# Expert layers whose first block of each expert has a fixed place

**Profile.** One profiled execution on the slowest core, in us unless ns is written; L12 is line 12 of the kernel. 1 busy time (PEld: TensorE's weight loads), 2 busy tenths in 40 slices (PEclk: granted clock), 3 DMA queues, 4 the chain that ended last, 5 costly groups with the idle time before them and its releaser, 6 DMA issues. The chain is left out here.

```text
span 1898.0 us, 22737 instructions
## 1 busy us (share of the span) xinstructions
PE 1133.0 (60%) x5644; PEld 714.0 (38%) x5644; DVE 1111.0 (59%) x1872; ACT 473.8 (25%) x881; POOL 613.8 (32%) x646
## 2 busy tenths in 40 slices
PE   5325547994085952552697704798566568749641
PEld 2202125773044720111454503576443134537530
DVE  5759974441554548999885694312457458364324
ACT  2143311221012542320211101332123146313210
POOL 0016613445531104652100082134403212125454
PEclk8669977997587976995898857899878689859985
DMA  6023329993207021411000011245301520188762
GB/s 214 1 92 133 133 67 272 316 313 104 77 24 111 3 92 45 153 68 66 1 0 1 1 15 29 90 138 150 92 5 33 71 33 3 63 254 254 224 183 87
DMA packets 139800, 190.28 MB, mean 100 GB/s; under 512 B 34800, under 2 KB 103554, under 8 KB 139084
## 3 DMA queue, kind: packets, MB, share of 16 engines
q1 hardware_dynamic: 106956, 139.76, 25.7%
q0 software_dynamic: 12608, 31.26, 5.9%
q10 hardware_dynamic: 20160, 18.36, 2.9%
HBM read 140.97 MB, written 35.45 MB: 93 GB/s over the span
## 5 line engine op out<-in xcount | busy, mean ns | idle before, releaser
L462 PE MATMUL psum<-l1s_conv_out,w_ident 128*128 128x512 f32 x128 | 65.0, 632 | 83.5 <-DVE l1s_conv_out L559 83.5
L1539 DVE TENSOR_REDUCE l3x_neg<-psum 128x2 f32<-128x512 f32 x128 | 80.9, 684 | 56.9 <-PE psum L1411 56.9
L462 PE MATMUL psum<-l0s_conv_out,w_ident 128*128 128x512 f32 x128 | 65.5, 637 | 81.3 <-DVE l0s_conv_out L559 81.3
L160 POOL TENSOR_SCALAR rstd<-moments 128x4 f32<-128x4 f32 x24 | 6.5, 272 | 319.9 <-DVE moments L143 319.9
L172 PE MATMUL psum<-w_ident,h 128*128 128x128 f32 x144 | 32.1, 415 | 120.7 <-DVE h L150 120.7
L1514 ACT ACTIVATE l3x_work<-psum 128x512 f32<-128x512 f32 x128 | 72.4, 598 | 83.0 <-PE psum L1433 82.7
L982 PE MATMUL psum<-l0f_w_in,l0f_xT 128*128 (+1 forms) x224 | 78.8, 475 | 14.6 <-ACT l0f_xT L1025 14.5
L428 POOL TENSOR_TENSOR l0s_xpad<-l0s_du,l0s_bc 128x1024 f32<-128x1024 f32 x32 | 75.3, 2354 | 32.5 <-DVE psum L555 32.3
L428 POOL TENSOR_TENSOR l1s_xpad<-l1s_du,l1s_bc 128x1024 f32<-128x1024 f32 x32 | 75.3, 2354 | 32.5 <-DVE psum L555 32.3
L982 PE MATMUL psum<-l3f_w_in,l3f_xT 128*128 (+1 forms) x256 | 60.0, 360 | 40.3 <-issue 19.5
L877 POOL DMA_INDIRECT l3f_x<-l3f_h_rows,l3f_token_now x64 | 61.7, 964 | 61.2 <-PE psum L973 46.8
(11 more groups left out here) (643 smaller groups left out, 3234.8 us busy)
## 6 DMA issues: line engine op xcount, KB each, us to landing
l0f_w_in<-in_l0f_w_in SPq DMA_DIRECT2D x56, 352.0 KB
l0s_bc<-l0s_scratch SPq DMA_DIRECT2D x16, 1024.0 KB, 5.1
l1s_bc<-l1s_scratch SPq DMA_DIRECT2D x16, 1024.0 KB, 5.3
l3f_w_in<-in_l3f_w_in SPq DMA_DIRECT2D x64, 192.0 KB
l0f_w_down<-in_l0f_w_down SPq DMA_DIRECT2D x56, 176.0 KB
l2f_w_in<-in_l2f_w_in SPq DMA_DIRECT2D x24, 352.0 KB
l3f_y_rows<-h SPq DMA_DIRECT2D x16, 512.0 KB, 7.2
l3f_y_rows<-l3f_y ACTq DMA_DIRECT2D x64, 128.0 KB
```

Source lines behind the costliest of these rows:

```text
L160: m.pool_order.link(pool, nc.gpsimd.tensor_scalar(m.rstd[:, 0, tiles], m.moments[:, tiles, 1], EPS, None, ALU.add))
L462: ins = nc.tensor.matmul(m.pair(2 + c)[:, cols], lhsT=m.ident[:], rhs=rhs[:, cols], start=start, stop=stop, skip_group_check=True)
L1539: ins = nc.vector.tensor_reduce(self.neg[k % 2][:, :, hl], bank[:, 0:self.keys].rearrange("p (q k) -> p q k", q=self.maxima), AX_X, ALU.ma ...
```

**Starting point.**

| what | number |
|---|---|
| median of three runs | 1904.66 us |
| the profiled execution, its time | 1899.87 us |
| its span | 1898.0 us |
| mean granted clock of TensorE | 0.815 |
| PE, DVE, POOL busy | 60%, 59%, 32% of the span |
| l0f_: first token gather, last token gather, first result gather, last addition begins | 298.6, 433.0, 435.6, 517.9 us |
| l2f_: first token gather, last token gather, first result gather | 1298.8, 1339.2, 1356.6 us |
| l3f_: lists of owners, first token gather, last token gather, last addition begins | 1676.1, 1693.6, 1823.7, 1886.5 us |

**Computes.**

```python
# l3f_: 64 experts, 4 per token, inner width 96 (l0f_: 16 experts, 6 per token, width 176;
#       l2f_: 8 experts, 2 per token, width 176, and a shared expert of width 704)
router_probs = softmax(x @ gate_weight.T)
top_v, top_i = top_k(router_probs, K)
top_v = top_v / max(top_v.sum(-1), 1e-12)
combine = zeros((T, E)).at[arange(T)[:, None], top_i].add(top_v)
def body(acc, expert):
    w1, w2, we = expert
    gate, up = split(x @ w1.T, 2, axis=-1)
    h = silu(gate) * up @ w2.T
    return acc + h * we[:, None]
```

**Modification.** Block b of the first E blocks now always belongs to expert b, whether or not it has tokens; the second and later blocks of all experts follow behind them, by list. So SyncE fetches the weights of the first `min(E, ahead)` blocks at the stage's start, ahead of the router's result; after those it fills, and then fetches up to block OWN without a list. The number of groups that is known beforehand, FEWEST, rises with E (8 to 16 in l3f_, 4 to 5 in l2f_, 12 as before in l0f_), and there are fewer fills by as much. The store of the normalized rows goes from SyncE's queue to ScalarE's. VectorE computes slots by two terms, and no longer the last block of each choice; TensorE's turn of those is gone. GpSimd starts the result gathers when all result blocks are stored, and goes tile by tile, the K choices of a tile one after the other.

```diff
-    FEWEST = K * T // P // GROUP
+    OWN = E if E <= ahead else E - GROUP
+    RUNNING = max(OWN, ahead)
+    FEWEST = max(K * T // P, E, RUNNING + GROUP) // GROUP
...
-            sp.wait_ge(m.h_ready, TILES * (n + 1))
-            sp.dma_start(h_rows.rearrange("(t p) d -> p t d", p=P), m.h[:]).then_inc(h_stored, 16)
-
-            with sp.Fori(FEWEST, GROUPS) as i:
-                sp.dma_start(y_groups[bass.ds(i, 1)].rearrange("o b p d -> p (o b) d"),
-                             m.h[:, 0:GROUP, :]).then_inc(filled, 16)
-            groups = group_count(sp)
-
-            def step(base, s, first, last):
-                e = sp.value_load(owners[0:1, bass.ds(base + s, 1)], min_val=0, max_val=E - 1)
+
+            def fetch(base, s, first, e):
...
+            def owned(base, s, first):
+                fetch(base, s, first, sp.value_load(owners[0:1, bass.ds(base + s, 1)], min_val=0, max_val=E - 1))
+
+            for b in range(min(OWN, ahead)):
+                fetch(b // GROUP * GROUP, b % GROUP, True, b)
+            sp.wait_ge(m.h_ready, TILES * (n + 1))
+            with sp.Fori(FEWEST, GROUPS) as i:
+                sp.dma_start(y_groups[bass.ds(i, 1)].rearrange("o b p d -> p (o b) d"),
+                             m.h[:, 0:GROUP, :]).then_inc(filled, 16)
+            for b in range(ahead, OWN):
+                fetch(b // GROUP * GROUP, b % GROUP, False, b)
+            groups = group_count(sp)
+            for b in range(OWN, ahead):
+                owned(b // GROUP * GROUP, b % GROUP, True)
+            with sp.Fori(RUNNING // GROUP, groups) as i:
                 for s in range(GROUP):
-                    step(i * GROUP, s, False, False)
+                    owned(i * GROUP, s, False)
...
-            pool.wait_ge(last_ready, 1)
-            pool.sem_inc(may_gather, 1)
-            for c in range(K):
-
-                if c < K - 1:
-                    last = pool.value_load(last_block[0:1, c:c + 1], min_val=0, max_val=BLOCKS - 1)
-                for s in range(GROUP):
-                    pool.wait_ge(y_stored[s], ((last + GROUP - s) >> 2 if c < K - 1 else groups) * 16 + 16)
-                    pool.sem_inc(may_gather, 1)
-                for t in range(TILES):
-                    q = c * TILES + t
-                    if q >= BACKS:
-                        pool.wait_ge(accumulated, q - BACKS + 1)
...
+            for s in range(GROUP):
+                pool.wait_ge(y_stored[s], groups * 16 + 16)
+                pool.sem_inc(may_gather, 1)
+            for q in range(K * TILES):
+                t, c = divmod(q, K)
+                if q >= BACKS:
+                    pool.wait_ge(accumulated, q - BACKS + 1)
...
+            act.wait_ge(m.h_ready, TILES * (n + 1))
+            act.dma_start(h_rows.rearrange("(t p) d -> p t d", p=P), m.h[:]).then_inc(h_stored, 16)
...
-            o.link(dve, nc.vector.tensor_tensor_scan(ends[:], blocks[:], blocks[:], 0.0, ALU.add, ALU.max))
+            o.link(dve, nc.vector.tensor_tensor_scan(ends[:], blocks[:], blocks[:], float(E), ALU.add, ALU.max))
...
-            o.link(dve, nc.vector.tensor_scalar(starts[:], starts[:], float(P), None, ALU.mult))
-            o.link(dve, nc.vector.tensor_tensor(slots[:], rank.rearrange("p (t e) -> p t e", e=E),
-                                                starts[:].unsqueeze(1).to_broadcast([P, TILES, E]), ALU.add))
+
+            o.link(dve, nc.vector.tensor_tensor(starts[:], starts[:], iota[:, 0:E], ALU.subtract))
+            o.link(dve, nc.vector.tensor_scalar(starts[:], starts[:], 1.0, float(P), ALU.subtract, ALU.mult))
+            ranks = rank.rearrange("p (t e) -> p t e", e=E)
+            o.mark(nc.vector.tensor_tensor(slots[:], ranks, first_slots[:].unsqueeze(1).to_broadcast([P, TILES, E]), ALU.add))
+            o.link(dve, nc.vector.scalar_tensor_tensor(out=picked[0][:], in0=ranks, scalar=float(P - 1),
+                                                       in1=starts[:].unsqueeze(1).to_broadcast([P, TILES, E]),
+                                                       op0=ALU.is_gt, op1=ALU.mult))
+            o.link(dve, nc.vector.tensor_tensor(slots[:], slots[:], picked[0][:], ALU.add))
             pick(slots, slot)
```

More of the change, by code:

```diff
@@ L665, in experts @@
     slot_index = sb(tag + "slot_index", [P, K, TILES], U32)
+    own = sb(tag + "own", [P, 1])
+    first_slots = sb(tag + "first_slots", [P, E])
     owner, groups_f = sb(tag + "owner", [P, 1]), sb(tag + "groups_f", [P, 1])
@@ L669, in experts @@
     more_turns = sb(tag + "more_turns", [1, 1], I32)
-    latest = sb(tag + "latest", [P, K])
-    last_block = sb(tag + "last_block", [1, K], I32)
     counting = sb(tag + "counting", [P, P, TILES], F16)
@@ L708, in experts @@
     table = bank(4)[:, 0:BLOCKS]
-    latest_rows = m.psum[0:1, 5 * 512:5 * 512 + K * P]
     xT_ps = [bank(i)[:, 0:D].rearrange("p (k t) -> p k t", t=P) for i in (0, 1)]
@@ L717, in experts @@
      in_done, silu_done, gate_done, g_turned, gT_ready, down_done, y_ready, filled, may_gather, may_load,
-     accumulated, latest_ready, latest_turned, last_ready) = (
+     accumulated) = (
         sem(s) for s in ("logits", "less_max", "exps", "shared", "goes", "counted", "owner", "owners_filled",
@@ L721, in experts @@
                          "xT", "in_done", "silu", "gate", "g_turned", "gT", "down_done", "y", "filled",
-                         "may_gather", "may_load", "accumulated", "latest", "latest_turned", "last"))
+                         "may_gather", "may_load", "accumulated"))
     in_loaded, down_loaded, y_stored = (
@@ L842, in step @@
                         loaded[s], 16)
-            for g in range(ahead // GROUP):
+            def owned(base, s, first):
[12 more added lines that the diff above has]
+            with sp.Fori(RUNNING // GROUP, groups) as i:
                 for s in range(GROUP):
-                    step(g * GROUP, s, True, False)
-            with sp.Fori(ahead // GROUP, groups) as i:
-                for s in range(GROUP):
-                    step(i * GROUP, s, False, False)
+                    owned(i * GROUP, s, False)
         @block.gpsimd
@@ L887, in _ @@
                     gather(i, s, False)
-            pool.wait_ge(last_ready, 1)
-            pool.sem_inc(may_gather, 1)
-            for c in range(K):
-                if c < K - 1:
-                    last = pool.value_load(last_block[0:1, c:c + 1], min_val=0, max_val=BLOCKS - 1)
-                for s in range(GROUP):
-                    pool.wait_ge(y_stored[s], ((last + GROUP - s) >> 2 if c < K - 1 else groups) * 16 + 16)
-                    pool.sem_inc(may_gather, 1)
-                for t in range(TILES):
-                    q = c * TILES + t
-                    if q >= BACKS:
-                        pool.wait_ge(accumulated, q - BACKS + 1)
-                    nc.gpsimd.indirect_dma_start(
-                        back[q % BACKS], None, y_rows, bass.IndirectOffsetOnAxis(ap=slot_index[:, c, t:t + 1], axis=0)).then_inc(
-                            back_loaded[q % BACKS], 16)
+            for s in range(GROUP):
[5 more added lines that the diff above has]
+                    pool.wait_ge(accumulated, q - BACKS + 1)
+                nc.gpsimd.indirect_dma_start(
+                    back[q % BACKS], None, y_rows, bass.IndirectOffsetOnAxis(ap=slot_index[:, c, t:t + 1], axis=0)).then_inc(
+                        back_loaded[q % BACKS], 16)
         @block.tensor
@@ L956, in _ @@
                     list_tokens(c)
[L958 to L962, removed]
             groups = group_count(pe)
@@ L1063, in _ @@
             o.mark(nc.vector.tensor_copy(number16[:], token[:]))
-            o.mark(nc.vector.tensor_scalar(limits[:], iota[:, 0:TILES], float(P), None, ALU.mult))
+            o.mark(nc.vector.tensor_scalar(limits[:], iota[:, 0:TILES], 1.0, float(P), ALU.add, ALU.mult))
+            o.mark(nc.vector.tensor_scalar(first_slots[:], iota[:, 0:E], float(P), None, ALU.mult))
+            o.mark(nc.vector.scalar_tensor_tensor(out=own[:], in0=token[:, 0:1], scalar=float(E), in1=token[:, 0:1],
+                                                  op0=ALU.is_lt, op1=ALU.mult))
             o.mark(nc.vector.tensor_scalar(earlier[:], iota[:, 0:TILES], float(K), None, ALU.mult))
@@ L1101, in _ @@
             o.link(dve, nc.vector.tensor_reduce(blocks[:], over[:], AX_X, ALU.add))
-            o.link(dve, nc.vector.tensor_tensor_scan(ends[:], blocks[:], blocks[:], 0.0, ALU.add, ALU.max))
+            o.link(dve, nc.vector.tensor_tensor_scan(ends[:], blocks[:], blocks[:], float(E), ALU.add, ALU.max))
             o.link(dve, nc.vector.tensor_scalar(starts[:], ends[:], token[:, 0:1], None, ALU.is_le))
             o.link(dve, nc.vector.tensor_reduce(owner[:], starts[:], AX_X, ALU.add))
-            o.link(dve, nc.vector.tensor_scalar(owner[:], owner[:], float(E - 1), None, ALU.min))
+            o.link(dve, nc.vector.tensor_scalar(owner[:], owner[:], own[:, 0:1], float(E - 1), ALU.add, ALU.min))
```

(10 more changed lines are left out.)

**After the run.** Faster: a run takes 1.5% less time than it did.

| | before | after |
|---|---|---|
| median | 1904.64 us (1898.16 to 1910.98, 8 runs) | 1875.44 us (1871.96 to 1883.39, 8 runs) |
| ratio after/before | | 0.9847, 95% interval 0.9825 to 0.987 |
| the profiled execution, its span | 1899.87, 1898.0 us | 1879.67, 1877.8 us |
| mean granted clock | 0.815 | 0.810 |

What follows compares the result with a forecast made beforehand. It took l3f_'s block stretch as bound by transfers. Gains of 26 us there, 6 in l0f_ and 7 in l3f_ from late gathers, less some 4 for routers, make 35 us: 1870 us, range 1852 to 1900.

Steps and rivals of the forecast that it cites:

- the block stretch was bound by transfers: l3f_ blocks: 137 us at 234 GB/s, bound by transfers; half the weight bytes leave, 1.7 us a block, gain 26 us.
- result gathers beside the blocks are dear: End of l0f_ and l3f_: last blocks crawl while early result gathers run; starting them late gains 6 and 7 us.
- nothing changes in l2f_: l2f_, 8 experts: no result gathers ran early there, so late gathers change nothing, 0 us.
- early weights do nothing in l0f_: l0f_, 16 experts: only the 6 us from late result gathers was forecast, no gain from early weights.
- the routers cost 4 us together: Routers of the three stages: longer, some 4 us in all, taken off the gains.
- The way to the other side: l3f_: very uneven routing, a block for each token-less expert adds five groups or more, about 40 us: 1912 us; slower 0.09.

**Why the prediction was right, and where its reasons were not.**

The forecast was 1870 us (1852 to 1900); measured were 1875.4, from 1904.6. The stages are l0f_ (16 experts), l2f_ (8) and l3f_ (64). In each, token gathers bring the rows of a block, and result gathers bring the finished rows back; "the list" is what the router leaves, the expert of every block.

**The main cause.** The gain is for the most part the lead of the weight fetches over the blocks in the 64-expert stage, which went from 253.1 to 224.4 us. With all fetches taken from the router's list after it, everything else as changed, that stage took 244.8 us and the kernel 1900.2, ratio 0.9997 to before (0.9966 to 1.0029): no gain that the runs can tell from none. With only the fetches of the first blocks (32 in that stage, 16 and 8 in the others) put ahead of the router again, the stage took 227.8 us and the kernel 1872.5, ratio 0.9834 (0.9806 to 0.9861). That one loop is 28 us between the medians; the traces have 17.0 of it in the 64-expert stage and 4.6 in the 16-expert stage. In the trace of before, a fetch command left 19.5 us ahead of its matmul at the first block and 3.4 us from the middle on; a block took 1.83 us in the first half and 2.57 after it. After the change the lead was never under 40 us, and a block took 1.90 us in the first half and 1.65 in the second. The other 8.3 us of the stage (253.1 to 244.8) came without early weights: 3.6 in the blocks' stretch, where the first fetch left 4.5 us sooner in part because the router's matmuls ran at a higher clock (below), 2.9 at the end, with the late result gathers, and 1.6 up to the first token gather. It was not the fills: before, the last of the 16 had left SyncE's queue 2.6 us ahead of the list.

**That the block stretch was bound by transfers: the step that failed.** I read 234 GB/s and a DMA share of 0.79 as the limit and divided the bytes left by a rate. With the same fetches as fixed commands right after the router, the engines moved 289 GB/s at a share of 0.97, and the stage took 232.3 us against 244.8 with the same bytes commanded from the list. What bound the second half before was SyncE itself: it made 28 blocks' commands from the list in the 68.5 us between 1757.2 and 1825.7, 2.5 us a block, with no wait in its queue, and its instructions were 33.5% of the chain of waits there, against none after. Fixed commands went at 1.1 us a block in the stage's start. The size came near all the same: I forecast 26 us, and measured were 18.0 us between the first and last token gather and about 6 more behind it, as the last blocks no longer waited for weights (the last store left 15.4 us after the last token gather with the list and late gathers, and 9.2 us with early weights). That was luck in part. The 1.7 us a block that the rate gave lies next to TensorE's own 1.64 (105 us busy for 64 blocks before), and it is TensorE that the second half came down to, at 1.65 us a block and 97% busy. On this the Trainium skill, "DMA: Bandwidth & Descriptors", Rules for kernel authors, says to issue a transfer early and wait on it late; the trace agrees, with 40 us and more of lead.

**That result gathers beside the blocks are dear, 6 us in l0f_ and 7 in l3f_: mis-sized.** The mechanism exists: unbroken result gathers delayed the last blocks, 44 us from last token gather to last store in l0f_ against 16.6 without. But in the kernel before, with nothing changed except that the result gathers waited for all blocks, the way from the last token gather to the last addition became 4.1 us shorter in l0f_ and 2.8 in l3f_ and 1.8 longer in l2f_, and the time moved by a ratio of 0.9983 (0.9959 to 1.0007). The term that was too small is the time from the last token gather to the first result gather. I took 17 us in l0f_ and 13 in l3f_; measured in that kernel were 19.2 and 18.1, the last 2.5 of them from the last store's command to the first result gather. With the weights early, early gathers were even the better choice in l3f_ (48.8 us from the last token gather to the last addition, against 53.6) and the worse in l0f_ (84.6 against 80.6).

**That nothing changes in l2f_: nearly.** The wait for the last store before any result gather, 2.5 us from the store's command, costs 1.7 us there. The Trainium skill, "DMA: Bandwidth & Descriptors", Anatomy of one DMA, says of transfers from GpSimd that completion makes most of their fixed cost, and that it can be long where the target is HBM; this store is ScalarE's, and no run here takes its 2.5 us apart.

**That early weights do nothing in l0f_: a term left out.** From the first to the last token gather l0f_ took 129.8 to 130.6 us in the four traces with early weights, and 134.4 to 136.2 in the four whose weights came after the router, the kernel before among them. These 4 us are not in the forecast. Why they come is open: in all of these kernels a fetch left at least 20 us ahead of its matmul in that stage.

**That the routers cost 4 us together.** From the stage's start to its first token gather l0f_ took 3.5 us more and l3f_ 1.4 less, so together they cost 2.1. VectorE's chain from the row maximum to the token table grew by 0.7 us in l0f_ and 1.7 in l3f_. The clock did more, both ways: the router's 32 matmuls took 4.03 us before and 6.85 after in l0f_, with a granted clock of 0.90 and 0.50 while they ran, and 6.93 and 3.89 us in l3f_, with 0.50 and 0.95. The level of 0.50 is 1.2 GHz. In l0f_ this is scatter, since the kernel whose only change is late result gathers, with the same instructions up to there, took 6.85 us too. In l3f_ it may not be: they took 6.93 us in both kernels that have the old start of the stage, and 3.7 to 3.9 us in all six that have the new one. What in the change brings that was not tried. Besides, the forecast of 26 us for the blocks already holds 1.5 us for a later start (64 blocks at 1.7 us are 28 us less than 137), which the 4 us seem to take off again.

**The way to the other side** was that giving every expert a block adds groups. It did not come: 56, 20 and 64 blocks ran before and after.

So the sum came near because its parts missed in both directions: some 24 us for 26 in the blocks of l3f_, 5 for 13 by the late gathers, 4 that were not foreseen in l0f_, and 2 for 4 in the routers.

**What to carry to other kernels.**

Compare when a fetch command leaves with when its data is used, block by block: a lead that shrinks to a constant few microseconds says that the fetches may set the pace, even where the profile puts the idle time down to another engine. Whether commands or bytes are behind it is settled by making the command cheaper and leaving the bytes: here that gave 12.5 us. A DMA share of 0.8 was no transfer limit here, and an empty list of waits on the issuing engine, with its instructions one behind the other, was the sign that it was itself the slow one. Fetching what is known ahead of a data-dependent step pays only as far as it keeps the lead to the end; how the rest is commanded then mattered little (3.4 us of the stage).

**What the runs showed of the hardware.**

A result gather of 128 rows of 1 KB holds GpSimd for 0.95 us and goes out every 1.25 us. When 16 to 24 of them followed each other without a pause, results of TensorE reached their readers late, by up to 27 us, in l0f_ with the DMA engines busy a third of the time (0.31). Timeline of the kernel before at the end of l0f_'s blocks, where all weights and tokens had landed (the last fetch command left at 423.2):

```profile
439.31 0.38 PE L973 MATMUL psum<-w_ident,l0f_x 128*128 128x128 f32 x2
...
440.71 0.38 PE L991 MATMUL psum<-w_ident,l0f_gated 128*88 128x128 f32 x2
...
441.80 0.38 PE L973 MATMUL psum<-w_ident,l0f_x 128*128 128x128 f32 x2
443.52 0.38 ACT L1025 ACTIVATE l0f_xT<-psum 128x256 f32<-128x256 f32 x1 [4.78 <-PE psum L973]
...
454.88 0.42 DVE L1155 COPY l0f_gatedT<-psum 88x256 f32<-88x256 f32 x1 [13.13 <-issue]
...
469.56 0.38 ACT L1025 ACTIVATE l0f_xT<-psum 128x256 f32<-128x256 f32 x1 [17.93 <-remote]
469.66 0.42 DVE L1155 COPY l0f_gatedT<-psum 88x256 f32<-88x256 f32 x1 [3.87 <-remote]
469.84 0.31 ACT L1031 ACTIVATE l0f_silu<-psum 128x176 f32<-128x176 f32 x1
```

The transposes of 439.31 are read at 443.52, those of 440.71 at 454.88 and those of 441.80 at 469.56, after which three readers go at once; the last gather of the succession began at 464.4. ScalarE's signals are not late: its copy of 443.52 releases the next matmul at 444.14. With pauses of 2.6 us between the gathers, in one execution, the delay was gone. SyncE ran late too, though it waited for nothing. In l3f_ before, 16 such gathers began between 1826.2 and 1845.1, and the first fetch commands of blocks 60, 61 and 62 of the 64 left so:

```profile
1825.70 0.35 SPq L841 DMA_DIRECT2D l3f_w_in<-in_l3f_w_in  x1
...
1829.06 0.69 SPq L841 DMA_DIRECT2D l3f_w_in<-in_l3f_w_in  x1
...
1843.99 0.72 SPq L841 DMA_DIRECT2D l3f_w_in<-in_l3f_w_in  x1
```

Between 1829 and 1849 most of SyncE's register instructions, 0.02 to 0.3 us long otherwise, took 0.7 us each, and 14.9 us passed from one block's command to the next. So it is not only signals of TensorE that were late. Whether the matmuls ran late or only their signals did, and what the gathers take from the other engines, is open: ends of matmuls are modelled in the profile.

A fetch command without a list cost SyncE 1.1 us a block (two transfers) at the start of l3f_, where no block ran. One from the list cost 1.75 us there. Beside running blocks it cost more, in straight code and in a loop alike: in the kernel before 2.6 us from block 12 to block 32 (straight code), and 2.5 us from there (the loop). In the kernel whose first 32 blocks were fetched early the loop took 3.5 us a block while GpSimd's token gathers left every 1.7 us, and 2.2 to 2.4 us after the last of them; in the kernel before it took its 2.5 us with a token gather every 2.5 us. That would fit a SyncE that is slower the more often GpSimd gathers, as with the result gathers above, but no run changed this alone.
